# Index vectors loaded on another queue, and the first group's spread and comparison placed before the table products

### Which function is being tuned?

```python
scale = mean(abs(W)); w_q = clip(round(W / (scale + 1e-8)), -1, 1) * scale
combined = concat([E_et[x], E_fc[i255], E_sc[i511], E_of[i127], E_tt[i63], E_rc[i3]], -1)   # 32 x 128 x 96
h = layer_norm(combined @ (W + (w_q - W)).T + b)                                            # 32 x 128 x 64
s = layernorm(h)
qs = einsum('bti,hij->bhtj', s, Q)
Omega = einsum('bhtj,buj->bhtu', qs, s) * tril
es = einsum('hij,buj->bhui', E, s)
h = h + einsum('bhtu,bhui->bti', Omega, es)
h = h + experts(layernorm(h))      # 8 experts, 64 -> 128 -> 64, gelu, the two best by softmax
```

### Which lines change?

The six loads of index vectors move from SyncE's queue, where they stood between the tables and Q, to ScalarE's queue, between W and the bias; SyncE issues Q right behind the tables. ScalarE converts the indices of group 0 before it copies the transposed tables, and those of group 1 after its copies of group 0. TensorE spreads group 0 before the four table products, and VectorE makes the one-hot matrix of group 0 before it splits the products. The waits ahead of these pieces are the same.

```diff
@@ -256,8 +256,6 @@
             for n, (t, (c, r)) in enumerate(zip(tables, place)):
                 v = t.shape[0]
                 sp.dma_start(emb[r:r + v, c, n * EMB:(n + 1) * EMB], t).then_inc(s_emb, 16)
-            for n, a in enumerate(idx):
-                sp.dma_start(idx_i[n:n + 1, :], a.rearrange("(a b) s -> a (b s)", a=1)).then_inc(s_idx, 16)
             sp.dma_start(q_raw[0:D, :, :], Q.rearrange("h i j -> i h j")).then_inc(s_q, 16)
             sp.dma_start(q_raw[D:P, :, :], Q.rearrange("h i j -> i h j")).then_inc(s_q, 16)
             sp.dma_start(gam[:, :], gamma.rearrange("(a n) -> a n", a=1).broadcast_to([P, D])).then_inc(s_gam, 16)
@@ -502,15 +500,6 @@
             dve.wait_ge(s_sel, 1)
             link(dve.tensor_copy(row_id[:, :], row_i[:, :]))
 
-            dve.wait_ge(pe_tab, 1)
-            product = bank[6][:, 0:NC * D].rearrange("p (c d) -> p c d", d=D)
-            link(dve.tensor_copy(tab[:, :, 0, :], product))
-            dve.tensor_tensor(tab_f[:, :, :], product, tab[:, :, 0, :], ALU.subtract).then_inc(z_read, 1)
-            dve.wait_ge(z_read, 1)
-            link(dve.tensor_copy(tab[:, :, 1, :], tab_f[:, :, :]))
-            dve.tensor_tensor(tab[:, :, 2, :], tab_f[:, :, :], tab[:, :, 1, :], ALU.subtract).then_inc(tab_ready, 1)
-
-
             def one_hot(g, u):
                 for c in range(NC):
                     if c == 0:
@@ -521,6 +510,17 @@
                         src = idx_c[:, u, c, :]
                     dve.tensor_scalar(hot[:, u, c, :], src, row_id[:, c:c + 1], None, ALU.is_equal).then_inc(hot_ready, 1)
 
+            one_hot(0, 0)
+
+            dve.wait_ge(pe_tab, 1)
+            product = bank[6][:, 0:NC * D].rearrange("p (c d) -> p c d", d=D)
+            link(dve.tensor_copy(tab[:, :, 0, :], product))
+            dve.tensor_tensor(tab_f[:, :, :], product, tab[:, :, 0, :], ALU.subtract).then_inc(z_read, 1)
+            dve.wait_ge(z_read, 1)
+            link(dve.tensor_copy(tab[:, :, 1, :], tab_f[:, :, :]))
+            dve.tensor_tensor(tab[:, :, 2, :], tab_f[:, :, :], tab[:, :, 1, :], ALU.subtract).then_inc(tab_ready, 1)
+
+
             def z_moments(g):
                 dve.wait_ge(z_read, g + 2)
                 for t in range(TG):
@@ -538,7 +538,6 @@
                     st.done(dve.tensor_scalar(down[:, k:k + 1], pow2[:, k:k + 1], 1.0 / LIFT[k], None, ALU.mult))
                 st.settle()
 
-            one_hot(0, 0)
             dve.wait_ge(s_q, 32)
             dve.tensor_reduce(peak[:, 0:1], q_raw[:, :, :], AX.XY, ALU.max, apply_absolute_value=True).then_inc(s_peak, 1)
             one_hot(1, 1)
@@ -862,22 +861,25 @@
         @block.scalar
         def _(act):
             act.dma_start(w_raw[:, :], W).then_inc(s_w, 16)
+            for n, a in enumerate(idx):
+                act.dma_start(idx_i[n:n + 1, :], a.rearrange("(a b) s -> a (b s)", a=1)).then_inc(s_idx, 16)
             act.dma_start(wT[KW:KW + 1, :], b.rearrange("(a n) -> a n", a=1)).then_inc(s_emb, 16)
 
             act.wait_ge(s_ones, 1)
             act.activation(tmp2[:, 0:1], ones[:, 0:1], ACT.Sqrt)
 
+
+            def idx_convert(g):
+                act.activation(idx_b[0:6, g * GC:(g + 1) * GC], idx_i[:, g * GC:(g + 1) * GC],
+                               ACT.Copy).then_inc(idx_ready, 1)
+
+            act.wait_ge(s_idx, 96)
+            act.wait_ge(idx_zero, 1)
+            idx_convert(0)
             for c in range(NC):
                 act.wait_ge(pe_embT, c + 1)
                 act.activation(embT[:, c, :], bank[1 + c][0:KW + 1, 0:P],
                                ACT.Copy).then_inc(embT_ready if c < NC - 1 else zT_read, 1)
-
-
-            act.wait_ge(s_idx, 96)
-            act.wait_ge(idx_zero, 1)
-            for g in range(2):
-                act.activation(idx_b[0:6, g * GC:(g + 1) * GC], idx_i[:, g * GC:(g + 1) * GC],
-                               ACT.Copy).then_inc(idx_ready, 1)
 
 
             def copies(g, u, first=False):
@@ -898,6 +900,7 @@
                                ACT.Copy).then_inc(z_read, 1)
 
             copies(0, 0, True)
+            idx_convert(1)
             copies(1, 1, True)
             act.wait_ge(scale_ready, 1)
             act.activation(q_hi[:, :], q_raw[:, :, :].rearrange("p h j -> p (h j)"), ACT.Copy,
@@ -1109,9 +1112,6 @@
             pe.transpose(bank[5][0:KW, 0:D], w_pos[:, :], ident[0:D, 0:D]).then_inc(pe_embT, 1)
             pe.wait_ge(embT_ready, 4)
             pe.wait_ge(zT_read, 1)
-            for c in range(NC):
-                mm = pe.matmul(bank[6][:, c * D:(c + 1) * D], embT[:, c, :], wT[:, :], start=True, stop=True)
-            mm.then_inc(pe_tab, 1)
 
 
             def spread_idx(g, first=False):
@@ -1150,6 +1150,9 @@
             pe.wait_ge(idx_ready, 1)
             pe.wait_ge(s_sel, 1)
             spread_idx(0, True)
+            for c in range(NC):
+                mm = pe.matmul(bank[6][:, c * D:(c + 1) * D], embT[:, c, :], wT[:, :], start=True, stop=True)
+            mm.then_inc(pe_tab, 1)
             pe.wait_ge(idx_ready, 2)
             spread_idx(1)
             pe.wait_ge(tab_ready, 1)
```

### Where does the old version spend its time?

How to read it: one execution, slowest core, us unless ns; L and a number is a source line. 1 busy time by engine, 2 the same in 40 slices (tenths; PEclk the granted TensorE clock), 3 DMA queues, 4 the chain that set the end, 5 groups by cost and what they waited for, 6 DMA issues and landing times.

```text
span 308.5 us, 4693 instructions
## 1 busy us (share of the span) xinstructions
PE 278.4 (90%) x1336; PEld 98.4 (32%) x1336; DVE 190.6 (62%) x485; ACT 150.8 (49%) x266; POOL 82.2 (27%) x178
## 2 busy tenths in 40 slices
PE   2779998898999999985991989999999999999994
PEld 2324566232333333320330332232323232323231
DVE  5656896897867858698563576644555446534341
ACT  3546742675646566450351464455453645454541
POOL 5230070364354462143089049400000000000000
PEclk9988996899999999996696899999999999999999
DMA  0620000000000000000000000000000000000000
GB/s 13 126 45 1 0 4 0 0 2 1 2 0 0 0 0 0 2 1 2 0 2 0 0 2 0 0 17 3 17 0 18 0 17 0 17 2 18 0 17 17
DMA packets 9354, 2.68 MB, mean 9 GB/s; under 512 B 8298, under 2 KB 9330, under 8 KB 9330
## 3 DMA queue, kind: packets, MB, share of 16 engines
q1 hardware_dynamic: 9254, 2.44, 3.7%
q10 hardware_dynamic: 82, 0.02, 0.0%
HBM read 1.42 MB, written 1.05 MB: 8 GB/s over the span
## 4 chain that ended last, share of the span: by engine, by line
PE 67%; DVE 12%; issue 9%; POOL 5%; ACT 3%; SPq 1%; DMA 1%; DVEq 1%; ACTq 0%; POOLq 0%
PE bank L1355 20%; PE bank L1262 10%; PE bank L1217 7%; PE bank L1205 5%; PE bank L1346 5%; PE bank L1191 4%; PE bank L1361 3%; DVE om L650 2%; PE bank L1227 2%; PE bank L1146 2%; PE bank L1234 2%; PE bank L1124 2%; DMA hid<-in_itok_BS_dram 1%; PE bank L1133 1%; PE bank L1182 1%
## 5 line engine op out<-in xcount | busy, mean ns | idle before, releaser
L840 DVE TENSOR_TENSOR hw<-hid,bank 128x512 f32<-128x512 f32 x64 | 43.9, 687 | 53.7 <-ACT hid L1046 49.2
L1046 ACT ACTIVATE hid<-bank,b_f,down 128x512 f32<-128x512 f32 x64 | 49.6, 775 | 50.2 <-PE bank L1262 50.2
L1355 PE MATMUL bank<-hw,w 128*64 128x512 f32 x128 | 67.2, 614 | 0.4 <-DVE hw L840 0.4
L650 DVE TENSOR_TENSOR om<-bank,causal_q 128x512 f32<-128x512 f32 x64 | 41.0, 682 | 23.7 <-PE bank L1205 23.3
L1217 PE MATMUL bank<-om,s 128*64 128x512 f32 x128 | 36.5, 649 | 6.7 <-ACT aT L958 6.6
L953 ACT ACTIVATE qh<-bank 128x512 f16<-128x512 f32 x32 | 19.1, 596 | 29.1 <-PE bank L1191 29.0
L958 ACT ACTIVATE aT<-bank 128x512 f32<-128x512 f32 x32 | 19.2, 601 | 14.6 <-PE bank L1217 14.6
L1262 PE MATMUL bank<-xT,w_hi 128*128 128x512 f16 (+1 forms) x64 | 24.6, 385 | 0.0
L1346 PE MATMUL bank<-gT,sel_w 96*128 96x512 f16 x64 | 24.2, 381 | 0.3 <-ACT gT L1052 0.3
L1262 PE MATMUL bank<-xT,w_lo 128*128 128x512 f16 (+1 forms) x64 | 24.2, 379 | 0.0
L679 DVE TENSOR_TENSOR ql<-bank,qh 128x512 f16<-128x512 f32 x32 | 21.8, 681 | 2.7 <-ACT qh L953 2.6
(11 more groups left out here) (226 smaller groups left out, 400.2 us busy)
## 6 DMA issues: line engine op xcount, KB each, us to landing
out_dram<-res SPq DMA_DIRECT2D x8, 128.0 KB, 2.0
w_raw<-in_L_ffn_W_dram SPq DMA_DIRECT2D x2, 256.0 KB
q_raw<-in_L_attn_Q_dram SPq DMA_DIRECT2D x2, 128.0 KB, 3.8
w<-in_L_ffn_W_dram SPq DMA_DIRECT2D x1, 256.0 KB
e_raw<-in_L_attn_E_dram SPq DMA_DIRECT2D x1, 128.0 KB
b_raw<-in_L_ffn_b_dram SPq DMA_DIRECT2D x6, 2.0 KB
hid<-in_itok_BS_dram SPq DMA_DIRECT2D x5, 16.0 KB
gam<-in_L_tok_gamma_dram SPq DMA_DIRECT2D x1, 32.0 KB, 4.6
```

What stands on the lines that cost most here:

```text
L650: dve.tensor_tensor(om8[:, n, :, :], bank[5 + OM_BANK[n]][:, :].rearrange("p (h t) -> p h t", t=P), causal_q[:, :].unsqueeze(1).broadcast_ ...
L840: dve.tensor_tensor(hw[:, e, :], hid[:, e, :], bank[3 + e % 2][:, :], ALU.mult).then_inc(hw_ready, 1)
L1046: act.activation(hid[:, e, :], bank[e % 2][:, :], ACT.Gelu, bias=b1_f[:, e:e + 1], scale=down[:, 1:2]).then_inc(hid_ready, 1)
L1355: mm = pe.matmul(bank[5 + u][o:o + D, :], w2[:, e, :], hw[:, e, :], start=(e == 1), stop=(e >= NX - 2))
```

### How long did it take before?

| | before |
|---|---|
| median of 3 runs | 312.21 us |
| lowest, highest | 310.54, 312.33 us |
| span of the profiled execution | 308.5 us |
| mean granted TensorE clock | 0.955 |
| PE (matmul) busy | 278.4 us, 90% |
| DVE (VectorE) busy | 190.6 us, 62% |
| ACT (ScalarE) busy | 150.8 us, 49% |
| POOL (GpSimd) busy | 82.2 us, 27% |

### Did it help?

The edit cost 0.61% of the run time.

| | before | changed |
|---|---|---|
| median of 21 runs each | 311.94 us | 313.7 us |
| ratio changed / before, 95% interval | | 1.0061 (1.0039 to 1.0083) |
| the same, measured a second time | 311.96 us (19 runs) | 313.7 us (10 runs), 1.0053 (1.0016 to 1.0091) |

The change makes the kernel slower by about 0.6%, 1.8 us. The prediction was 311.0 us with a range of 309.6 to 312.6 us.

What follows compares the result with a forecast made beforehand. The prediction took the opening as bound first by the index vectors, then by the scale of Q. A first look-up copy about 1.2 us earlier gave 312.2 - 1.2 = 311.0 us, range 309.6 to 312.6 us.

Steps and rivals of the forecast that it cites:

- The first spread starts at 7.5 to 8.5 us: Opening, TensorE: the first spread of indices starts about when the table products did, near 7.5 to 8.5 us, instead of 11.20.
- way to the other side: Opening loads: if both queues share issuing, last table and bias come 2 to 3 us late; kernel takes 313.0 us.
- The split tables and the peak of Q come 1.0 to 1.5 us earlier: Opening, VectorE: with spread, products and splits in series, part of the 3.7 us index gain survives, 1.0 to 1.5 us.
- The reduction follows the peak by 3.35 us: Opening, GpSimd: the reduction still trails Q's peak by 3.35 us, so the first look-up copy comes about 1.2 us earlier.
- the other reading: Opening, GpSimd: its 6.6 us idle time is preparation running from its index conversion; the gain is then nearer 2 us.
- Everything after the copy follows without slack: After the first look-up copy: the chain follows without slack, 290 us of work untouched, so 1.2 us comes off 312.2.

### Why the prediction of a small gain was wrong

The forecast was 311.0 us (309.6 to 312.6), about 1.2 us gained; the kernel lost 1.8 us, 0.6%.

**The main cause of the measured outcome.** The change brings three of VectorE's comparisons (the one-hot matrix of group 1) and GpSimd's conversion of the remaining indices to the same time: the comparisons start at 17.43 us instead of 15.40 us, the conversions at 17.44 us instead of 18.63 us. The scale of Q, for which ScalarE and with it the whole loop of groups wait, stands behind these comparisons in VectorE's order. A comparison of bf16 data in SBUF takes 0.35 us alone; in the changed kernel two of the three took 1.17 and 1.19 us while GpSimd ran its two conversions of 1.03 us, so the three took 2.57 us instead of 0.87 us. The scale started at 19.92 us instead of 18.60 us and the first copy of a look-up, with which the loop begins, at 21.29 us instead of 19.99 us. With the conversions held back until the scale was formed, and nothing else altered in the changed kernel, the comparisons took 0.87 us, the copy came at 19.69 us, and the kernel took 0.9% less than the kernel before (ratio 0.9909, 0.9873 to 0.9945). The same hold in the kernel before changed nothing (1.0016, 0.9978 to 1.0055). The Trainium skill, "SBUF — State Buffer", section "Who interferes with whom", says that VectorE in its two-port modes, which such comparisons can enter, and GpSimd lock each other out for whole instructions. The trace agrees: each of the two slow comparisons is longer by about 0.8 us beside a conversion of 1.03 us.

**"The first spread starts at 7.5 to 8.5 us": this step failed first.** TensorE's first spread of the indices started at 11.06 us, nearly as late as before the change (11.20 us). The indices did come sooner (converted at 8.60 us instead of 10.51 us), but the tables came later: their transposes started at 9.34 us instead of 5.73 us. Each index vector moves as one 16 KB packet, of 0.61 to 1.18 us here. On SyncE's queue these packets stood behind the tables; on ScalarE's queue they run while the tables come in, and the last table packet starts at 7.86 us instead of 5.26 us. The Trainium skill, "DMA: Bandwidth & Descriptors", section "Queues, rings and completion order", says that a DMA engine takes turns between its queues packet by packet; the times of the packets agree with it: the last table packets start from 5.83, 6.66 and 7.82 us, each time as a 16 KB packet of the other queue has ended. The records do not name the engine that carried a packet. The prediction had named late tables as its way to the other side, to 313.0 us, but for a wrong reason, shared issuing, and for the bias; that 313.0 us lies near the measured 313.7 us is luck. SyncE's issues were not slowed (the last table was issued at 4.14 us against 4.09 us), and with the bias issued ahead of the indices the transposes still started at 9.30 us. With the indices in 512-byte runs the last table packet came at 5.73 us, though twelve issues of 0.61 us and the bias behind them then cost more than this gave (ratio 1.0257).

**"The split tables and the peak of Q come 1.0 to 1.5 us earlier": failed.** VectorE finds the peak, the greatest absolute value of Q, behind the splits. Spread, products and splits in series were right as a mechanism, but from a start at 11.06 us they put the end of the peak at 16.86 us instead of 14.83 us, 2.0 us later. With the new order of work but the index loads back on SyncE's queue the peak ended at 17.78 us, so the order of work alone makes it late too.

**"The reduction follows the peak by 3.35 us": failed, and the other reading was right.** The prediction had named the other reading itself: a preparation of GpSimd's that runs from its conversion of indices and does not wait for the peak. The traces bear it out, though no record shows what GpSimd does in that time. In the changed kernel the reduction shows 0.13 us after the peak; with the old order it showed 6.3 and 6.6 us after GpSimd's conversion, in two profiles, while the peak had long been there. So the kernel before had 3.35 us of slack there. This slack swallowed the 2.0 us by which the peak came later; with the conversions held back the scale started at 18.30 us, no later than before. The gain of nearly 2 us that the prediction tied to this reading did not come: the reduction came only 1.2 us sooner (16.99 us against 18.19 us), held by the late peak, and the collision then took more than that. The prediction took slack for a delay that moves with its start.

**"Everything after the copy follows without slack": only roughly.** The granted clock of TensorE moves the end by as much as the change does. From the copy to the end of the opening's last comparison (that of group 6, ahead of the first layer norm) it took 15.4 us in a profile with the upper level (2.4 GHz) throughout, 17.0 us in the kernel before, with one stretch at 1.2 GHz, and 18.55 us in the changed kernel, with a stretch twice as long. The kernel before with GpSimd's conversions held, whose copy came at 20.07 us, took 18.3 us for the same work, also with a stretch twice as long, so this length is not fixed by the time of the copy. In the changed kernel with the conversions held back TensorE had no gap ahead of the loop and kept the upper level: 15.5 us from the copy. The whole times are stepped in the same way: of 21 executions of the kernel before 8 lie between 309.4 and 310.7 us and 9 between 311.5 and 312.4 us, and of 21 of the changed kernel 6 lie between 311.5 and 312.4 us and 10 between 313.4 and 314.0 us.

So the cause of the later copy is shown. That it makes up the 0.6% rests on the two measurements of the changed kernel (1.0061 and 1.0053) and on the hold that takes the loss away. Two measurements do not fit as well: with the index vectors described as 32 rows, which left their packets and the collision as they were, the ratio was 1.0018 (0.9983 to 1.0053), and with the new order of work but the old loads, where the collision was there too, 0.9988 (0.9959 to 1.0018). How a later copy passes into the time of one execution depends on the clock and stays partly open. No run moved the loads and kept the old order of work.

### What carries over to other kernels?

An instruction that follows its input after some microseconds of unexplained idle time may be waiting for something else; if so, that time is slack that absorbs a late input, and it must not be added to it. Before work is moved, look at what will then run on GpSimd beside VectorE's SBUF-to-SBUF instructions (0.35 us alone and up to 1.19 us beside it here), and at what stands behind them in VectorE's order. A load that is to come sooner must be compared with the loads that it will run beside: here each long row was one long packet, and small loads on another queue waited for it.

### What did the runs show of the hardware that was not expected?

- Six vectors of 16 KB, each into one partition, move as single packets of 0.61 to 1.18 us in series, and 64-byte packets issued on the other queue wait for them: the last started 2.6 us later. Describing a vector as 32 rows left the packets as they were.
- A comparison of VectorE that reads PSUM was not slowed beside GpSimd's conversions: in the kernel before it took 0.75 us at 19.72 us, under conversions from 18.63 us on, and 0.74 us at 14.74 us, with no conversion beside it.
- TensorE's clock amplifies or hides small shifts. In the changed kernel TensorE waited 2.12 us for the first copy, and the granted clock was 0.50 from 22 to 25.4 us and 0.54 to 28.8 us; with the conversions held it had no such gap, and the clock stayed at 1.00. From the copy to the end of the opening's last comparison it took 18.55 us in the first and 15.5 us in the second. A gap alone does not decide it: with the vectors described as 32 rows TensorE waited 1.30 us at the same place, and the clock stayed at 1.00.
